# A four-layer graph network on one core: PSUM operands in layer two, half-chunk signals in layer three, and a new order of the node groups before layer four

**Profile.** One profiled execution on the slowest core, in us unless ns is written; L12 is line 12 of the kernel. 1 busy time (PEld: TensorE's weight loads), 2 busy tenths in 40 slices (PEclk: granted clock), 3 DMA queues, 4 the chain that ended last, 5 costly groups with the idle time before them and its releaser, 6 DMA issues.

```text
span 6121.4 us, 30819 instructions
## 1 busy us (share of the span) xinstructions
PE 1628.5 (27%) x6494; PEld 813.7 (13%) x6494; DVE 2855.3 (47%) x7271; ACT 1069.3 (17%) x3209; POOL 3562.1 (58%) x3641
## 2 busy tenths in 40 slices
PE   4630000010000000003376666666673301000002
PEld 1430000010000000001122222222222301000002
DVE  2343533253353554563155555555567533444344
ACT  1100000000000000001155555555563100000000
POOL 5356666646676667655545545444544375676764
PEclk6765555555555555556688888888886555555555
DMA  3212222221122222221133333333343121222221
GB/s 130 108 62 72 77 71 64 65 83 47 48 72 58 72 72 66 72 68 36 43 113 141 141 140 141 136 132 133 136 152 125 42 61 54 71 73 82 61 77 64
DMA packets 184805, 529.82 MB, mean 87 GB/s; under 512 B 70390, under 2 KB 74482, under 8 KB 168088
## 3 DMA queue, kind: packets, MB, share of 16 engines
q1 hardware_dynamic: 66744, 397.64, 17.3%
q0 software_dynamic: 117856, 130.03, 9.1%
HBM read 185.67 MB, written 341.57 MB: 86 GB/s over the span
## 4 chain that ended last, share of the span: by engine, by line
DVE 28%; another core or an unknown queue 17%; issue 11%; PE 10%; ACT 7%; POOL 2%; DMA 1%; DVEq 0%; POOLq 0%; ACTq 0%
DVE AR L1500 11%; PE ps L1102 6%; DVE AR L736 5%; ACT AR L1248 3%; DVE AR L801 3%; PE ps L1118 2%; ACT AR L1109 2%; POOL AR L182 2%; DVE AR L1491 1%; DVE AR L755 1%; DVE AR L757 1%; DVE AR L789 1%; DVE ps L1487 1%; PE ps L1404 1%
## 5 line engine op out<-in xcount | busy, mean ns | idle before, releaser
L182 POOL DMA_INDIRECT AR<-xt,Si x2496 | 2442.9, 979 | 1595.6 <-issue 747.4
L182 POOL DMA_INDIRECT AR<-y,R x752 | 716.6, 953 | 482.7 <-issue 223.1
L1262 DVE SCALAR_TENSOR_TENSOR AR<-AR,gf 128x390 f32<-128x390 f32 x780 | 485.6, 623 | 581.7 <-ACT AR L1248 294.0
L1102 PE MATMUL ps<-AR,WLR 128*128 128x512 f32 x1248 | 713.9, 701 | 127.8 <-issue 66.0
L1500 DVE SCALAR_TENSOR_TENSOR AR<-AR,gf 128x128 f32<-128x128 f32 x831 | 295.4, 355 | 472.2 <-DVE AR L1500 387.2
L1248 ACT ACTIVATE AR<-AR 128x64 f32<-128x64 f32 x1664 | 504.8, 356 | 0.0
L1109 ACT ACTIVATE AR<-ps 128x512 f32<-128x512 f32 x624 | 375.3, 602 | 129.0 <-remote 47.3
L736 DVE SCALAR_TENSOR_TENSOR AR<-AR,gf 128x64 f32<-128x64 f32 x831 | 234.8, 283 | 324.7 <-remote 187.5
L902 PE MATMUL ps<-AR,ones 128*128 128x384 f32 (+1 forms) x6 | 3.7, 758 | 1404.0 <-DVE AR L863 1404.0
L351 DVE TENSOR_TENSOR AR<-AR,ps 128x1568 bf16<-128x1568 int32 x52 | 92.8, 1784 | 534.9 <-remote 459.6
L359 PE MATMUL ps<-AR 128*98 128x64 bf16 x832 | 80.1, 270 | 902.5 <-DVE AR L353 636.4
(11 more groups left out here) (289 smaller groups left out, 2903.2 us busy)
## 6 DMA issues: line engine op xcount, KB each, us to landing
s<-AR SPq DMA_DIRECT2D x52, 3168.0 KB
AR<-xd SPq DMA_DIRECT2D x104, 512.0 KB
s<-AR SPq DMA_DIRECT2D x52, 1024.0 KB
AR<-xt,Si POOLq DMA_INDIRECT x2496
s<-AR SPq DMA_DIRECT2D x52, 528.0 KB
xd<-AR SPq DMA_DIRECT2D x52, 512.0 KB
s<-AR SPq DMA_DIRECT2D x52, 512.0 KB
y<-AR SPq DMA_DIRECT2D x24, 1024.0 KB
```

Of the source, the lines that this page charges most:

```text
L182: g.indirect_dma_start(out=o, out_offset=None, in_=table, in_offset=bass.IndirectOffsetOnAxis(ap=idx, axis=0)).then_inc(S[sem], 16)
L1102: t.matmul(PS[2 + k % 3][:], WLR[:, ch * P:(ch + 1) * P], XT2[:, u % 6, :], start=True, stop=True).then_inc(S["pm"], 1)
L1262: m = v.scalar_tensor_tensor(out=Sv[:, j, 0:HW], in0=Sv[:, j - 1, 0:HW], scalar=gf[:, c * CH + j:c * CH + j + 1], in1=Sv[:, j, 0:HW], op0= ...
```

**Old kernel.**

| engine or line | busy us | share or count | mean ns of one |
| --- | --- | --- | --- |
| VectorE | 2855.3 | 47% | |
| ScalarE | 1069.3 | 17% | |
| TensorE, matmuls | 1628.5 | 27% | |
| GpSimd | 3562.1 | 58% | |
| gathers of rows by edge (L182, from xt) | 2442.9 | x2496 | 979 |
| ScalarE's scaled copy, 128x64 (L1248) | 504.8 | x1664 | 356 |
| ScalarE's ReLU, 128x512 (L1109) | 375.3 | x624 | 602 |

**Task.**

```python
# layer 2 (AGNN): cosine attention, softmax over each node's edges, weighted sum
xn = x * rsqrt(sum(x * x, -1, keepdims=True) + 1e-8)
att = beta[0] * sum(xn[dst] * xn[src], -1)
e = exp(att - segment_max(att, dst)[dst])
x = layernorm(x + segment_sum((e / segment_sum(e, dst)[dst])[:, None] * x[src], dst))
# layer 3 (GATv2, 6 heads; every node also has an edge to itself)
s = leaky_relu((x @ W_l)[src] + (x @ W_r)[dst], 0.2)     # (edges, 6, 64)
e = einsum('ehf,hf->eh', s, att)
p = exp(e - segment_max(e, dst)[dst])
alpha = p / (segment_sum(p, dst)[dst] + 1e-16)
out = segment_sum(alpha[:, :, None] * (x @ W_l)[src], dst)
x = layernorm(x + selu(out.mean(axis=1) + bias))
# layer 4 then gathers the rows of this x by src
```

**Change tried.** Layer two: the carried destination rows and a second copy of the exponentials lie in PSUM. The product with the gathered rows becomes two instructions of 8 columns, and ScalarE writes the exponentials twice. Layer three: a chunk's gathers signal by halves on two semaphores, the turns wait for the half they read, and ScalarE's last logits come ahead of and inside the last products. Node groups after layer three: the exponents of the next group come before this group's sum, three heads of the own-edge product go to ScalarE (21 scaled copies a group), the turned rows and the projection's PSUM bank are doubled, SELU uses two ScalarE and two VectorE instructions, and a group is finished two turns after its weights instead of beside them. Parts of the diff that only rename or move are left out.

```diff
-    return sum(16 * CH * len(range(b, NCH, n)) for n in (N0, 4, NX, 4)[0:L] if b < n)
+
+
+    return sum(16 * CH // h * len(range(b // h, NCH, n)) for n, h in ((N0, 1), (4, 1), (NX, 2), (4, 1))[0:L] if b // h < n)
...
+        pw1 = PS[4][:, 0:2 * (CH + 1)].rearrange("p (k j) -> p k j", k=2)
+        def xf1(c, j):
+
+            return PS[2 * (c % 2) + j // 8][:, j % 8 * D:(j % 8 + 1) * D]
...
                 if c >= 2:
-                    e.wait_ge(S["q1"], q1_at(c - 2) + 1)
+                    e.wait_ge(S["q1"], q1_at(c - 2) + 2)
             e.wait_ge(S["f1"], 16 * c + j)
-            v.scalar_tensor_tensor(out=XFv[:, j, :], in0=XFv[:, j - 1, :] if j else XFp[:, CH - 1, :],
+            v.scalar_tensor_tensor(out=xf1(c, j), in0=xf1(c, j - 1) if j else xf1(c - 1, CH - 1),
                                    scalar=gf[:, c * CH + j:c * CH + j + 1], in1=XBv[:, j, :],
                                    op0=ALU.mult, op1=ALU.add).then_inc(S["f1"], 1)
...
+            if n and i != 1:
                 e.wait_ge(S["q1"], n)
             if i == 0:
                 e.wait_ge(S["f1"], 16 * (c + 1))
                 e.wait_ge(S[f"g_{c % 4}"], gathered_before(1, c % 4) + 16 * CH * (c // 4 + 1))
-                m = v.tensor_tensor(TM1, Gv[:, :, 0:D], XFv, ALU.mult)
-            elif i == 1:
+            if i <= 1:
+                m = v.tensor_tensor(TM1[:, 8 * i:8 * i + 8, :], Gv[:, 8 * i:8 * i + 8, 0:D],
+                                    PS[2 * (c % 2) + i][:].rearrange("p (j d) -> p j d", j=8), ALU.mult)
...
         def exp1_a(e, c):
             n_ = CH + 1 if c else CH
-            e.wait_ge(S["q1"], q1_at(c) + (7 if c else 6))
+            e.wait_ge(S["q1"], q1_at(c) + (8 if c else 7))
+            if c >= 2:
+                e.wait_ge(S["p1"], 2 * (c - 1))
+            s.activation(pw1[:, c % 2, 0:n_], pf1[:, c % 2, 0:n_], ACT.Exp).then_inc(S["x1"], 1)
             s.activation(pf1[:, c % 2, 0:n_], pf1[:, c % 2, 0:n_], ACT.Exp).then_inc(S["x1"], 1)
 
         def px1(e, c):
             Gv = G1[:, c % 4, :].rearrange("p (j d) -> p j d", j=CH)
             Sv = S1[:, c % 3, :].rearrange("p (j d) -> p j d", j=CH)
-            pe_ = pf1[:, c % 2, 0:CH]
-            e.wait_ge(S["x1"], c + 1)
+            pe_ = pw1[:, c % 2, 0:CH]
+            e.wait_ge(S["x1"], 2 * (c + 1))
...
-                gather(xsv(c)[:, j, 0:D], xt2, Si[:, c * CH + j:c * CH + j + 1], f"g_{c % NX}")
+                gather(xsv(c)[:, j, 0:D], xt2, Si[:, c * CH + j:c * CH + j + 1], f"g_{2 * (c % NX) + j // 8}")
...
+            if q % 2 == 0:
+                k = 2 * (c % NX) + q // 2
+                e.wait_ge(S[f"g_{k}"], gathered_before(2, k) + 8 * CH * (c // NX + 1))
             if q == 0:
-                e.wait_ge(S[f"g_{c % NX}"], gathered_before(2, c % NX) + 16 * CH * (c // NX + 1))
                 e.wait_ge(S["f2"], 16 * c + 15)
...
-                if c + 1 < NCH:
-                    exp2_a(e, c + 1)
-                    at = 0
-                    for n, i in enumerate(A_ORDER):
-                        if c + 3 < NCH:
-                            chunk2_a(e, c + 3, i)
-                        while at * 18 < (n + 1) * 33:
-                            px2_a(e, c + 1, at)
-                            at += 1
+            for c in range(NCH - 1):
                 if c == NCH - 3:
                     for ch in range(3):
                         pm_a(e, NCH * NGR - 1, ch)
-                    pe_a(e, NCH - 1)
-                    pf_a(e, NCH - 1)
+                exp2_a(e, c + 1)
+                at = 0
+                for n, i in enumerate(A_ORDER):
+                    if c + 3 < NCH:
+                        chunk2_a(e, c + 3, i)
+                    elif c == NCH - 3 and n in (7, 10):
+                        (pe_a if n == 7 else pf_a)(e, NCH - 1)
+                    while at * 18 < (n + 1) * 33:
+                        px2_a(e, c + 1, at)
...
+        def head2_v(e, q):
+
+            nb = sums2(q)
             sl = slice(q * GN, (q + 1) * GN)
-            mm, w1, w3_, dd = (wv[:, i, :].rearrange("p (l h) -> p l h", h=H) for i in range(4))
-            nv = nb[:, :, 0:HW].rearrange("p l (h d) -> p l h d", h=H)
-            Uv = U[:, q % 2, :].rearrange("p (l h d) -> p l h d", l=GN, h=H)
-            Tv = TU.rearrange("p l (h d) -> p l h d", h=H)
-            sh = [P, GN, H, D]
+            mm, w1, w3_ = heads(wv[:, 4, :]), heads(wv[:, q % 2, :]), heads(wv[:, 2 + q % 2, :])
             c = wvc
             e.wait_ge(S[f"nod_{q % 2}"], 2 * 16 * GN * len(range(q % 2, NG, 2)) + 16 * GN * (q // 2 + 1))
-            if q:
-                e.wait_ge(S["u"], q)
             c.then(lambda: v.tensor_tensor(mm, nb[:, :, HW:], es[:, sl, :], ALU.max))
             c.then(lambda: v.tensor_tensor(w1, nb[:, :, HW:], mm, ALU.subtract))
             c.up(v.tensor_tensor(w3_, es[:, sl, :], mm, ALU.subtract))
+
+        def weighted_v(e, q):
+            w1, w3_, dd = heads(wv[:, q % 2, :]), heads(wv[:, 2 + q % 2, :]), heads(wv[:, 5, :])
+            nv = sums2(q)[:, :, 0:HW].rearrange("p l (h d) -> p l h d", h=H)
+            sl = slice(q * GN, (q + 1) * GN)
+            Uv = U[:, q % 2, :].rearrange("p (l h d) -> p l h d", l=GN, h=H)
+            Tv = TU.rearrange("p l (h d) -> p l h d", h=H)
+            c = wvc
             e.wait_ge(S["wva"], 2 * (q + 1))
             c.up(v.tensor_tensor(dd, nv[:, :, :, D], w1, ALU.mult))
             c.then(lambda: v.tensor_tensor(dd, dd, w3_, ALU.add))
             c.then(lambda: v.tensor_scalar(dd, dd, 1e-16, float(H), op0=ALU.add, op1=ALU.mult))
             c.then(lambda: v.reciprocal(dd, dd))
-            c.then(lambda: v.tensor_tensor(w1, w1, dd, ALU.mult))
-            c.up(v.tensor_tensor(w3_, w3_, dd, ALU.mult))
+            c.then(lambda: v.tensor_tensor(w3_, w3_, dd, ALU.mult))
+            c.up(v.tensor_tensor(w1, w1, dd, ALU.mult))
             if q >= 2:
                 e.wait_ge(S["ut"], 6 * (q - 1))
-            c.then(lambda: v.tensor_tensor(Uv, nv[:, :, :, 0:D], bc(w1.unsqueeze(3), sh), ALU.mult))
-            tuc.up(v.tensor_tensor(Tv, bc(X[:, sl, :].unsqueeze(2), sh), bc(w3_.unsqueeze(3), sh), ALU.mult))
-            c.hold()
-            tuc.hold()
+            c.then(lambda: v.tensor_tensor(Uv, nv[:, :, :, 0:D], bc(w1.unsqueeze(3), [P, GN, H, D]), ALU.mult))
+            if q:
+                e.wait_ge(S["u"], q)
+            tuc.up(v.tensor_tensor(Tv[:, :, 0:HT, :], bc(X[:, sl, :].unsqueeze(2), [P, GN, HT, D]),
+                                   bc(w3_[:, :, 0:HT].unsqueeze(3), [P, GN, HT, D]), ALU.mult))
+
+        def weighted_sum_v(e, q):
+            e.wait_ge(S["wv"], KW * (q + 1))
+            e.wait_ge(S["tu"], q + 1)
+            e.wait_ge(S["tua"], GN * (H - HT) * (q + 1))
             v.tensor_tensor(U[:, q % 2, :], U[:, q % 2, :], TU.rearrange("p l d -> p (l d)"), ALU.add).then_inc(S["u"], 1)
 
+        def weighted_a(e, q):
+
+            w3_ = heads(wv[:, 2 + q % 2, :])
+            e.wait_ge(S["wv"], KW * q + 8)
+            if q:
+                e.wait_ge(S["u"], q)
+            for l in range(GN):
+                for h in range(HT, H):
+                    s.activation(TU[:, l, h * D:(h + 1) * D], X[:, q * GN + l, :], ACT.Copy,
+                                 scale=w3_[:, l, h:h + 1]).then_inc(S["tua"], 1)
...
+            if q >= 2:
+                e.wait_ge(S["fin"], 1 + KF * (q - 2))
             for l in range(GN):
                 for ch in range(3):
-                    k_ = 3 * l + ch
-                    m = t.matmul(PS[2][:, l * D:(l + 1) * D], UT[:, k_ * P:(k_ + 1) * P], W2[:, ch, :],
+                    m = t.matmul(PS[2 + q % 2][:, l * D:(l + 1) * D], ut(q, 3 * l + ch), W2[:, ch, :],
                                  start=(ch == 0), stop=(ch == 2))
...
+        def bias2_v(e, q):
+            e.wait_ge(S["uo"], q + 1)
+            o2 = O2[:, q % 2, :].rearrange("p (l d) -> p l d", l=GN)
+            ps2 = PS[2 + q % 2][:, 0:GN * D].rearrange("p (l d) -> p l d", d=D)
+            fc.then(lambda: v.tensor_tensor(o2, ps2, bc(b2[:].unsqueeze(1), [P, GN, D]), ALU.add))
...
-            sh = [P, GN, D]
+            e.wait_ge(S["fina"], 3 * q + 2)
+            c.then(lambda: v.scalar_tensor_tensor(out=O3, in0=O3, scalar=LAM * ALP, in1=RO, op0=ALU.min, op1=ALU.add))
+            c.then(lambda: v.scalar_tensor_tensor(out=o2, in0=O3, scalar=-LAM * ALP, in1=X[:, sl, :], op0=ALU.add, op1=ALU.add))
...
+        def norm2_v(e, q):
+            sl = slice(q * GN, (q + 1) * GN)
+            o2 = O2[:, q % 2, :].rearrange("p (l d) -> p l d", l=GN)
+            e.wait_ge(S["fina"], 3 * (q + 1))
+            fc.then(lambda: v.reciprocal(rs, rs))
+            fc.hold()
             if q:
+            v.tensor_tensor(X[:, sl, :], o2, bc(rs.unsqueeze(2), [P, GN, D]), ALU.mult).then_inc(S["kn"], 1)
+
+        def finish_a(e, q):
+            o2 = O2[:, q % 2, :].rearrange("p (l d) -> p l d", l=GN)
+            e.wait_ge(S["fin"], KF * q + 1)
+            if q:
```

(129 more changed lines are left out.)

35 lines of the change are left out of this document (9 added, 26 removed), and 2 rows, old and new, of the table names.

**Effect.** New time over old: 0.9963, so close to no change.

The change takes the kernel from a median of 6120.84 us to 6102.12 us (21 runs each); the ratio is 0.9963, with a 95% interval of 0.9951 to 0.9974. It is faster, by about a third of what was forecast. The profiled execution after took 6088.97 us, with a span of 6087.2 us.

What follows compares the result with a forecast made beforehand. GpSimd was taken to bound layer two, ScalarE and TensorE layer three, alternating VectorE and TensorE the node groups. Gains of 28 + 8 + 20 = 56 us took 6110.65 us to 6055 us, range 6005 to 6098.

Steps and rivals of the forecast that it cites:

- layer two's 28 us gain: Layer two, GpSimd as fullest engine: PSUM operands shorten gathers by 42 us over 52 chunks; about half, with shorter waits, returns.
- Layer three's 8 us: Layer three, paced by ScalarE and TensorE: 5 us from half signals at the start, 3 us from earlier logits at the end.
- The node groups' 20 us: Node groups after layer three: a turn falls from 21.8 us to 17 to 18 us, saving 20 us over seven groups.
- ScalarE's 21 scaled copies: Node groups: 21 copies of 0.36 us put 7.5 us on ScalarE ahead of the sum.
- The way to the other side: VectorE's slow stretches set layer two, and ScalarE's copies eat the node groups' gain: 6140 us; slower by over 0.3%: 0.07.
- the loss of 42 us: Layer two, in the case for a slower kernel: the extra instructions lengthen each chunk by 0.8 us, 42 us.

**Why the prediction was wrong.**

**What happened.** The kernel got 0.37% faster because the node groups between the third and the fourth layer take 37 us less, and it didn't get faster by more because layer two takes some 10 to 20 us more. With the new order of the node groups alone on the kernel before, the ratio was 0.9928 (6179.05 against 6221.04 us); with layer two's part alone it was 1.0024 (6236.62 against 6221.04 us), and 1.0020 on another chip (6133.45 against 6123.24 us). The forecast was 6055 us with a range of 6005 to 6098 us, 56 us less than the 6110.65 us of the first three runs; the median of 6102.12 us lies above it and is 18.7 us less than the 6120.84 us measured beside it. The two large errors went against each other: the node groups gave 37 us instead of 20 us, and layer two took 10 to 20 us instead of giving 28 us. By the forecast's own 20 us for the node groups the miss would have been larger.

**The step that failed: layer two's 28 us gain.** The prediction took GpSimd as layer two's limit, because it was about 96% occupied, and credited half of the time by which VectorE's products lengthen the gathers; for the added instructions it named a cost but put none into the sum. The shortening came and was larger than credited (997 to 947 ns, 41.0 us in all), yet the stage grew from 1232.7 to 1252.6 us. VectorE was the limit: it waited for gathers only 18.1 us of the stage before and 17.7 us after, worked 621 and 624 us, and stood idle between its own instructions for the other 593 and 611 us. GpSimd waited 190.6 us for buffers instead of 113.9 us, since VectorE frees them. VectorE works in two ways there: a chunk takes 11.5 us in one and some 40 us in the other, where dependent 0.28 us instructions start at steps of 1.40 us instead of 0.20 us. GpSimd's runs of gathers have part in that: in both kernels the slow stretches began some 19 to 29 us after the gathers had begun again, once 45 us, and ended 2 to 14 us after they had stopped. An extra small instruction of GpSimd after each gather, the PSUM operands left in place, made the stage 30.6 us shorter (1250.5 to 1219.9 us) and took the kernel from a ratio of 1.0020 to 0.9968. With a pause of some 13 us after every 16 gathers no slow stretch was left and a chunk took about 33 us, but there VectorE worked almost only while GpSimd paused. So an occupied engine was read as the limit, where the engine that it feeds was, and that one slows down when GpSimd gathers for long without a gap.

**What of the contention was right.** By the Trainium skill, SBUF — State Buffer, section "SBUF: two separate sides", a VectorE operation with two SBUF inputs holds the ports that it shares with GpSimd against a GpSimd operation that reads SBUF, and the other one blocks. The trace agrees: a gather that met such a product took 2.00 us instead of 0.94 us, and with PSUM operands the mean fell from 997 to 947 ns. Only that blocking wasn't what the stage waited for.

**What in layer two stays open.** Which operand in PSUM carries the cost isn't shown: the weighted product in PSUM alone gave 1.0003 (0.9985 to 1.0021), and the fills and the first product weren't moved alone. The longer fills, 291 instead of 283 ns, aren't enough, as VectorE's work in the stage grew by only 3.1 us. That gathers which VectorE no longer holds up come closer together, and so bring on the slow stretches sooner, is a guess that no run tested by itself. Dividing the first product alone, all in SBUF, took the stage to 1203.6 us, against 1220.6 us with layer two unchanged on the same chip, and the kernel to a ratio of 0.9949. That was against my expectation and isn't explained; the slow stretches came less often there. What in the chip makes VectorE slow isn't shown by any run.

**Layer three's 8 us.** The forecast gave 5 us to the half signals and 3 us to the earlier logits at the end. The first logits came 6.5 us sooner after the first fill (3074.8 - 2963.1 = 111.7 us instead of 3070.0 - 2951.8 = 118.2 us), about the 5 us forecast. The earlier logits at the end did less than they moved: the last ones came 27.4 instead of 22.0 us ahead of the last sum. In all the stage is 2.7 us shorter, less than the unchanged stages scatter.

**The node groups' 20 us: right way, size and wait off.** A turn, from one group to the next, was put at 17 to 18 us and is 15.0 us. The wait was misread: VectorE was said to wait out the projection's 9.24 us, but it stood idle for only 3.0 us of it, and 4.6 us in all, in a turn in which it worked 17.2 us. The 21.8 us of a turn held for three of the six. The term that was mis-sized is ScalarE's 21 scaled copies: at 0.36 us each they were put at 7.5 us, but consecutive copies overlap, and the 21 took 5.12 us, so the sum isn't kept waiting and VectorE has no gap. With all six heads on VectorE a turn took 16.4 us, so the copies are worth 1.4 of the 6.8 us. The other 5.4 us are 4.0 us of idle time that went with the new order and 1.4 us of work that went with the shorter SELU. TensorE, whose projection stood for 9.24 us at a granted clock of 0.50, did it in 4.90 us in a turn of the kernel after, in a stretch with a mean of 0.71; VectorE didn't wait for it there.

**The way to the other side.** The prediction's strongest rival named layer two's slow stretches of VectorE and was given too little weight. In that it was right, though the loss of 42 us that it put on the added instructions came to 10 to 20 us for the whole part, and the loss it expected from ScalarE's copies didn't come. The slow stretches were to be seen in the profile before: 324.7 us of idle time ahead of the fills of layer two, of which 90.7 us by the trace was a wait for the fill before.

**What to carry to other kernels.**

An engine that is 96% occupied isn't the limit if its consumer hardly ever waits for it: look first at what the consumer waits for, here 18.1 us for gathers in a stage of 1232.7 us, and where an engine waits for its own last result far longer than elsewhere, find out when that happens before taking work off its neighbour. Making a producer denser can make its consumer slower; here a kernel with a small extra instruction after each gather was faster. In a chain of groups over three engines, finish a group some turns later rather than in the turn that it is computed in, and count short instructions in a row by the distance of their starts, not by their mean duration.

**What the runs showed of the hardware that wasn't expected.**

- VectorE has slow stretches in which dependent instructions of 0.28 us start at steps of 1.40 us instead of some 0.2 to 0.4 us. In layer two they begin some 19 to 29 us (once 45 us) after GpSimd's gathers have begun again, and only after 78 to 83 us with the first product divided in SBUF. They end 2 to 15 us after the gathers have stopped. With a pause of some 13 us after every 16 gathers there were none (idle time ahead of the fills 10.1 us instead of 324.7 us).
- 830 extra instructions on GpSimd, 119.5 us busy, made a stage 30.6 us shorter (1250.5 to 1219.9 us), and the median of the kernel went from 6133.45 to 6104.02 us.
- 21 ScalarE copies of 128x64, 0.34 us each by the group's mean, took 5.12 us in a row, 0.24 us apiece.
